# A four-layer graph network on one core: the first graph layer's projection and factors placed earlier, linear maps and their norms joined

### Which function is being tuned?

```python
# network 0: three attention layers
for l in range(3):
    h = z @ W[l]
    e = leaky_relu((h @ a_src[l])[src] + (h @ a_dst[l])[dst], 0.2)
    p = exp(e - segment_max(e, dst)[dst])
    z = segment_sum((p / segment_sum(p, dst)[dst])[:, None] * h[src], dst) + b[l]
    z = relu((z - mean(z, 0)) * rsqrt(var(z, 0) + EPS))
x = layernorm(x + z)
# network 1: two graph convolutions with column norms
h = batchnorm(x, g_in, be_in)
h = relu(batchnorm(gcn_conv(h, w1, b1), g1, be1))      # 128 -> 256 columns
h = relu(batchnorm(gcn_conv(h, w2, b2), g2, be2))
x = layernorm(x + h)
# network 2: three relations, four heads (not touched); x = layernorm(x + ...)
# network 3: attention over edges, then
y = batchnorm(out @ wo + bo + x, g1, be1)
h = gelu(y @ w1 + b1) @ w2 + b2
x = layernorm(x + batchnorm(h + y, g2, be2))
```

### What was edited?

In the preparation, x is turned to columns, and the first attention layer's projection is computed into a buffer that lives until that layer's end. The softmax of the relation weights is issued earlier. At the count stage's end, behind the last move of counts, the engines form the factors, the target addends and the first three sets of values, and split two of them (the low half of the second in the layer's phase). The first layer's phase then starts at its sums; its counts are loaded into two other staging slots, without the wait for the last stores, which VectorE and SyncE take later. The buffers that are shared are placed at the right side of the on-chip memory, values and target addends in the rooms of the one-hot tiles. The last clean-up of semaphores between the count stage and layer 0 goes.

A new phase, `linear_norm`, replaces three linear maps with the column norms behind them: statistics are taken tile by tile behind the moves out of the accumulators, and with two outputs the first one's norm is applied while the second's map runs.

```diff
@@ prepare @@
             @block.scalar
...
+                act.wait_ge(keys_ready, 2)
+                for n in range(7):
+                    w = min(4 * P, N - 4 * P * n)
+                    act.wait_ge(xturned, min(4 * n + 4, NB))
+                    act.activation(K.zT[:, 4 * P * n:4 * P * n + w], K.ps[:, x_bank(n), 0:w], ACT.Copy).then_inc(xmoved, 1)
                 act.wait_ge(relw_ready, 1)
                 act.activation(K.relw[:, 3:6], K.relw[:, 0:3], ACT.Exp).then_inc(relw_exp, 1)
+                clear(K.total[:].rearrange("p a h d -> p (a h d)"))
+                for n, (b0, b1) in enumerate(TRIPLES):
+                    act.wait_ge(proj, b1)
+                    act.activation(K.hx[:, b0:b1, 0:D + 2], K.ps[0:P, 5 + n % 3, 0:(b1 - b0) * (D + 2)]
+                                   .rearrange("p (b f) -> p b f", f=D + 2), ACT.Copy).then_inc(projv, 1)
...
             @block.tensor
...
+                for b in range(NB):
+                    if b % 4 == 0 and b >= 12:
+                        pe.wait_ge(xmoved, b // 4 - 2)
+                    pe.transpose(K.ps[:, x_bank(b // 4), b % 4 * P:b % 4 * P + P], K.x[:, b], K.ident[0:P, 0:P]
+                                 ).then_inc(xturned, 1)
                 pe.wait_ge(filled, 27)
...
+                pe.wait_ge(wext_ready, 1)
+                pe.wait_ge(rows_ready, 1)
+                pe.wait_ge(xmoved, 7)
+                for n, (b0, b1) in enumerate(TRIPLES):
+                    if n >= 3:
+                        pe.wait_ge(projv, n - 2)
+                    for b in range(b0, b1):
+                        pe.matmul(K.ps[0:P, 5 + n % 3, (b - b0) * (D + 2):(b - b0 + 1) * (D + 2)], K.zT[:, P * b:P * b + P],
+                                  K.wext[:, 0, 0:D + 2], start=True, stop=True).then_inc(proj, 1)
                 pe.wait_ge(based, 1)
...
@@ count_edges @@
+                pool.wait_ge(Q.mx, 2)
+                pool.partition_all_reduce(Q.gmax[:, 1], Q.gmax[:, 0], P, bass.bass_isa.ReduceOp.max).then_inc(Q.mxr, 1)
...
             @block.vector
...
-                for bank in range(0, 7, 2):
-                    v.tensor_copy(*columns_of(v, bank))
+                link = Chain(v, Q.own)
+                v.wait_ge(still, 1)
+                Q.factors(v, link, projected=True)
+                Q.values(v, 0)
+                Q.addends(v, link)
+                Q.values(v, 1)
+                Q.low(v, 0)
+                Q.values(v, 2)
...
             @block.tensor
...
+                pe.wait_ge(taken, NB * (P // DG) + OHS)
+                pe.sem_inc(still, 1)
                 add_up(NB, 0, own=False)
-                for n in range(NB):
-                    if n == 4 * OHS:
+                for m in range(7):
+                    w = min(500, N - 500 * m)
+                    if m == OHS:
                         pe.wait_ge(moved, 5 * NB + 2)
-                    pe.transpose(K.ps[:, n // 4, (n % 4) * P:(n % 4 + 1) * P], K.x[:, n], K.ident[0:P, 0:P]
-                                 ).then_inc(turned, 1)
+                    pe.matmul(K.ps[0:P, m, 0:w], K.wext[:, 0, D + 1:D + 2].to_broadcast([D, P]),
+                              K.zT[:, 500 * m:500 * m + w], start=True, stop=True).then_inc(Q.adp, 1)
             @block.scalar
...
                 move_total(NB, 0)
-                for bank in range(1, 7, 2):
-                    act.activation(*columns_of(act, bank), ACT.Copy)
+                Q.exp_of_sources(act)
+                for m in range(7):
+                    n = min(4, NB - 4 * m)
+                    act.wait_ge(Q.adp, m + 1)
+                    act.activation(ad[:, 4 * m:4 * m + n, 0:P], K.ps[0:P, m, 0:n * P].rearrange("p (b c) -> p b c", c=P),
+                                   ACT.Copy).then_inc(Q.adt, 1)
+                Q.high(act, 0)
+                Q.exp_of_addends(act)
+                Q.high(act, 1)
...
-def layer_one(nc, K, S, tag, k, counts, bias, degree=False, behind_stores=False):
+def layer_one(nc, K, S, tag, k, counts, bias, degree=False, early=False):
     F, AHEAD = D + 2, 3
-    VALUES_AFTER, LOW_AFTER = {1: 2, 5: 3, 10: 4}, {3: 1, 8: 2, 13: 3, 18: 4}
-    HIGH_AFTER = {1: 1, 4: 2, 9: 3, 14: 4}
+    if early:
+        VALUES_AFTER, LOW_AFTER, HIGH_AFTER = {5: 3, 10: 4}, {6: 2, 11: 3, 16: 4}, {2: 2, 8: 3, 13: 4}
+    else:
+        VALUES_AFTER, LOW_AFTER, HIGH_AFTER = {1: 2, 5: 3, 10: 4}, {3: 1, 8: 2, 13: 3, 18: 4}, {1: 1, 4: 2, 9: 3, 14: 4}
...
-        hx = sb("hx", [P, NB, D + 8], F32)
-        Q = Scores(sb, lambda n: S(tag + "_" + n), 1, F, hx, 5)
-        ad = sb("ad", [P, NB, P], F32)
-        if behind_stores:
+        if early:
+            Q = Scores(sb, lambda n: S(tag + "_" + n), 1, F, K.hx, 3, like=K.first)
+            ad = K.lo_room[:].bitcast(F32)[:, 0:NB * P].rearrange("p (b c) -> p b c", c=P)
+        else:
+            Q = Scores(sb, lambda n: S(tag + "_" + n), 1, F, sb("hx", [P, NB, D + 8], F32), 5)
+            ad = sb("ad", [P, NB, P], F32)
+        if early:
             room = K.stage[:].rearrange("p a r h d -> p (a r h d)")
-            ct = room[:, 0:125 * PAD].rearrange("p (c b s d) -> p c b s d", c=5, b=5, s=5)
-            sel = room[0:P, 125 * PAD:175 * PAD].rearrange("p (s a b d) -> p s a b d", s=5, a=2, b=5)
-            tmp = room[0:P, 175 * PAD:175 * PAD + 10 * F].bitcast(F32).rearrange("p (b f) -> p b f", f=F)
+            ct = room[:, R * NB * PAD:R * NB * PAD + 125 * PAD].rearrange("p (c b s d) -> p c b s d", c=5, b=5, s=5)
+            sel = room[0:P, 0:50 * PAD].rearrange("p (s a b d) -> p s a b d", s=5, a=2, b=5)
+            tmp = room[0:P, 50 * PAD:50 * PAD + 10 * F].bitcast(F32).rearrange("p (b f) -> p b f", f=F)
...
             @block.sync
             def _(sp):
-                if behind_stores:
-                    sp.wait_ge(K.stored, 64 * NB + 64 * STAGES)
                 for c in range(5):
                     sp.dma_start(ct[:, c], counts[:, 0:5, 5 * c:5 * c + 5]).then_inc(landed[c], 16)
+                if early:
+                    sp.wait_ge(K.stored, 64 * NB + 64 * STAGES)
             @block.scalar
...
-                Q.move_and_exp(act, K)
...
+                if early:
+                    act.sem_inc(Q.part, 2)
+                else:
...
             @block.vector
...
-                Q.factors(v, link)
-                Q.values(v, 0)
-                Q.addends(v, link)
-                Q.values(v, 1)
-                Q.low(v, 0)
+                if early:
+                    v.sem_inc(Q.vals_ready, 12)
+                    v.sem_inc(Q.ready, 1)
+                    Q.low(v, 1)
+                    v.wait_ge(K.stored, 64 * NB + 64 * STAGES)
...
             @block.tensor
...
-                Q.project(pe, K, k)
...
+                if not early:
+                    Q.project(pe, K, k)
...
+def linear_norm(nc, K, S, tag, outs):
+    HALF = 1700
+    steps = [(o, m) for o in range(len(outs)) for m in range(7)]
+    cols = lambda m: slice(500 * m, min(500 * m + 500, N))
+    by_act = outs[0][3] is None
+    with ExitStack() as ctx:
+        sb = lambda name, shape, dt: ctx.enter_context(nc.sbuf_tensor(tag + name, shape, dt))
+        st = sb("st", [D, len(outs), 7, 6], F32)
+        mv = sb("mv", [D, len(outs), 2], F32)
+        sc = sb("sc", [D, len(outs), 2], F32)
+        done, taken, own, known, rstd, ready = (S(tag + "_" + n) for n in (
+            "done", "taken", "own", "known", "rstd", "ready"))
+        def drained(n):
+            o, m = steps[n]
+            return outs[o][0][:, cols(m)], K.ps[:, n % 8, 0:cols(m).stop - 500 * m]
+        with nc.Block() as block:
+            @block.tensor
+            def _(pe):
+                for n, (o, m) in enumerate(steps):
+                    if n >= 8:
+                        pe.wait_ge(taken, n - 7)
+                    terms = outs[o][1]
+                    for i, (wt, src) in enumerate(terms):
+                        ins = pe.matmul(drained(n)[1], wt, src[:, cols(m)], start=(i == 0), stop=(i == len(terms) - 1))
+                    ins.then_inc(done, 1)
+            @block.scalar
+            def _(act):
+                def root(o):
+                    act.wait_ge(known, o + 1)
+                    act.activation(mv[:, o, 1:2], mv[:, o, 1:2], ACT.Sqrt).then_inc(rstd, 1)
+                def second_half(o):
+                    act.wait_ge(ready, o + 1)
+                    dst = outs[o][0]
+                    act.activation(dst[:, HALF:N], dst[:, HALF:N], ACT.Relu if outs[o][6] else ACT.Identity,
+                                   bias=sc[:, o, 1:2], scale=sc[:, o, 0:1])
+                if by_act:
+                    for n, (o, m) in enumerate(steps):
+                        act.wait_ge(done, n + 1)
+                        dst, got = drained(n)
+                        act.activation(dst, got, ACT.Identity, bias=outs[o][2]).then_inc(taken, 1)
+                        if o > 0 and m == 2:
+                            root(o - 1)
+                        if o > 0 and m == 4:
```

(143 more changed lines are left out.)

28 lines of the change are left out of this document (18 added, 10 removed).

### Where does the old version spend its time?

How to read it: one execution, slowest core, us unless ns; L and a number is a source line. 1 busy time by engine, 2 the same in 40 slices (tenths; PEclk the granted TensorE clock), 3 DMA queues, 4 the chain that set the end, 5 groups by cost and what they waited for, 6 DMA issues and landing times. The chain is left out here.

```text
span 2506.9 us, 89069 instructions
## 1 busy us (share of the span) xinstructions
PE 2111.8 (84%) x34009; PEld 1858.4 (74%) x34009; DVE 2052.8 (82%) x4459; ACT 1779.4 (71%) x3000; POOL 123.7 (5%) x158
## 2 busy tenths in 40 slices
PE   4999999799799799496957998879998899969845
PEld 3655555699699699395947888879997899959823
DVE  7999999788788787616169999999999999975864
ACT  6999999766666666302048999789997999927622
POOL 2111111000000000000000000000000000001500
PEclk8999999999899899698988999999999899989967
DMA  4355555543342342282812333223321333125200
GB/s 109 157 209 209 209 209 209 199 133 104 96 142 92 106 139 84 76 252 68 261 66 63 105 103 87 68 89 97 114 83 48 100 105 102 43 77 162 91 0 26
DMA packets 178870, 294.07 MB, mean 117 GB/s; under 512 B 6384, under 2 KB 158835, under 8 KB 178591
## 3 DMA queue, kind: packets, MB, share of 16 engines
q1 hardware_dynamic: 177802, 288.86, 34.8%
q0 software_dynamic: 800, 1.26, 0.2%
HBM read 205.62 MB, written 84.47 MB: 116 GB/s over the span
## 5 line engine op out<-in xcount | busy, mean ns | idle before, releaser
L1184 ACT ACTIVATE relmsk<-relad,relthr 125x625 bf16 (+1 forms) x1080 | 770.8, 807 | 19.2 <-DVE relsel L1241 18.5
L1391 PE MATMUL ps<-relmv,relsel 125*128 125x66 f16 x15000 | 739.4, 197 | 32.0 <-DVE relsel L1241 26.6
L1391 PEld LDWEIGHTS ps<-relmv,relsel 125*128 125x128 f16 x15000 | 687.5, 101 | 50.3 <-DVE relsel L1241 29.1
L1395 PE MATMUL ps<-relmv,relct 125*128 125x132 f16 x3750 | 545.9, 230 | 1.8 <-issue 1.8
L1241 DVE TENSOR_TENSOR relsel<-relmsk,relct 125x1920 f16<-125x1920 bf16 (+1 forms) x375 | 416.4, 1110 | 11.7 <-ACT relmsk L1184 11.7
L1236 DVE SCALAR_TENSOR_TENSOR relsel<-relad,relthr,relct 125x625 f16<-125x625 f16 (+1 forms) x420 | 364.8, 877 | 7.8 <-DVE relnum L1270 5.5
L453 ACT ACTIVATE stage<-ps 125x375 f32 x625 | 314.1, 604 | 37.7 <-PE ps L393 33.5
L346 DVE TENSOR_SCALAR col<-iota_col,window_col 125x376 bf16<-125x376 f16 x1250 | 309.8, 317 | 3.5 <-PE ps L393 3.5
L393 PE MATMUL ps<-col,lo 125*125 125x375 bf16 x1250 | 289.7, 344 | 17.8 <-DVE col L346 17.5
L1395 PEld LDWEIGHTS ps<-relmv,relct 125*128 125x128 f16 x3750 | 247.2, 99 | 2.0 <-issue 2.0
L393 PEld LDWEIGHTS ps<-col,lo 125*125 125x125 bf16 x1250 | 136.6, 139 | 144.2 <-DVE col L346 141.4
(11 more groups left out here) (479 smaller groups left out, 2787.6 us busy)
## 6 DMA issues: line engine op xcount, KB each, us to landing
counts<-stage SPq DMA_DIRECT2D x75, 800.0 KB, 4.8
ct<-counts_all SPq DMA_DIRECT2D x75, 800.0 KB, 4.6
relct<-counts SPq DMA_DIRECT2D x75, 800.0 KB, 4.9
counts_all<-total SPq DMA_DIRECT2D x25, 800.0 KB, 7.3
stage<-counts_all SPq DMA_DIRECT2D x25, 800.0 KB, 4.4
g1ct<-counts_all SPq DMA_DIRECT2D x25, 800.0 KB, 4.6
g2ct<-counts_all SPq DMA_DIRECT2D x25, 800.0 KB, 4.6
relad<-ad_rows SPq DMA_DIRECT2D x12, 1250.0 KB
```

The costliest lines, as they stand in the source:

```text
L1184: act.activation(msk[:, s % 5, n, :, 0:P], ad[:, bass.ds(g % 2, 1), h] .rearrange("p a (b d) -> p (a b) d", d=PAD)[:, :, 0:P], ACT.Relu, b ...
L1391: pe.matmul(K.ps[:, b, 2 * h * F:2 * (h + 1) * F], sel[:, s % 5, h, b], vs[:, (h * 2 + p) * 2 * F:(h * 2 + p + 1) * 2 * F], start=False, s ...
L1395: ins = pe.matmul(K.ps[:, b, 0:2 * HF].rearrange("p (h a f) -> p h a f", h=H, a=2)[:, :, 1], ct[0:P, s // 5, b, s % 5], vs[:, (4 + p) * HF ...
```

### How fast was the old version?

| | |
|---|---|
| measured time, median | 2509.31 us |
| profiled execution | 2508.73 us |
| its span | 2506.9 us |
| TensorE, matmuls | 2111.8 us busy (84%) |
| VectorE | 2052.8 us busy (82%) |
| ScalarE | 1779.4 us busy (71%) |
| GpSimd | 123.7 us busy (5%) |
| mean granted TensorE clock | 0.929 |

### Did it help?

About level: a run takes 0.35% less time than it did.

With the change the kernel takes 2500.18 us (median of 7 runs, 2497.57 to 2500.89) against 2508.34 us before in the same runs: ratio 0.9965, 95% interval 0.9956 to 0.9975, some 8 us where 20 were forecast. The profiled execution took 2500.23 us, its span 2498.1 us against 2506.9 us.

What follows compares the result with a forecast made beforehand. The 25.95 us gap before layer 0's first accumulating matmul was taken as bound by a serial chain, not an engine's throughput. Terms: -7 - 2 + 2 - 9 - 3.5 - 0.7 = -20.2 us, so 2489 us, range 2480 to 2498.

Steps and rivals of the forecast that it cites:

- the largest single term: Map of two outputs: first norm runs under the second's matmuls, with most of the second's statistics; about 9 us less.
- the first graph layer: Layer 0: 7 us off the gap before its first accumulating matmul, and an estimated 2 us off group 0.
- The step that failed: Last totals to layer 0's first accumulating matmul: projection out, factors earlier, 25.95 us to some 19 us, 7 us less.
- The first load of counts: Gap before layer 0: listed in the some 19 us that stay, beside VectorE's chain, a phase boundary and one split.
- the preparation: Before the count stage: 7.38 us of projections fit only in part into TensorE's 6.23 us of idleness; 2 us added.
- Group 0: Layer 0's first group: one set of values and one or two splits less on VectorE, an estimated 2 us less.
- The joined map of two outputs: Linear map with two norms: 7.33 + 3.77 minus some 2 us of extra ScalarE work, about 9 us less.
- The last network's two norms: Last map, paced by TensorE: statistics hide but for the last tile, 3.5 us; map before, paced by VectorE: 0.7 us.
- The strongest way to the other side: Projection, copies and moved buffers hold up window transposes and count stage by 6%, 27 us; kernel ends at 2516; slower 0.02.

### Why was the prediction wrong?

The forecast was 2489 us, 20 us faster, with 2480 as the fast end and 2498 as the slow one; the kernel took 2500.18 us, 8 us faster. The direction was right, and so was the largest single term; the first graph layer was not.

Below, the stretch is the time from ScalarE's fourth move of the last block's totals, at the count stage's end, to the first graph layer's first accumulating matmul: 28.55 us before, 29.33 us with the change.

- **The main cause: the reduction over partitions on GpSimd came onto the path, and it starts some 5.7 us behind the additions that it follows.** The step that failed said that without the projection the way from the last totals on TensorE to layer 0's first matmul is VectorE's chain, a phase boundary and one load, some 19 us in place of 25.95 us, so 7 us go; it had no term for GpSimd. That engine adds the last diagonal of the counts with plain additions, and between these and the reduction a change of its configuration stands in its queue. Before, the change came at 460.5 while the projection ran, and the reduction started 0.13 us after its input at 469.39. With the change the input was ready at 457.91, GpSimd ended its additions at 458.60 and reconfigured, and the reduction started at 464.25, 5.65 us later; the way from the last totals took 26.25 us. With the last additions moved to VectorE alone, GpSimd reconfigured 16 us early, the reduction started 0.13 us after its input, the stretch fell from 29.33 to 22.58 us (the way from the last totals to 19.62 us, near the forecast's 19, though 2.78 us of it are still a wait for the load), and the kernel took 2491.48 us, ratio 0.9935 (0.9909 to 0.9961) against 0.9965 for the change. With the loop's last step merely written out behind the loop the gap stayed, at 5.77 us, so leaving the loop is not the cause. What GpSimd does in the gap no row shows; that it is the change of configuration is read from where the event stands. The Trainium skill, "GPSIMD Engine Reference", section "2.1 Instruction dispatch", states that the first call to a freshly loaded kernel on this engine pays about 6 us with no instruction of its own in the profile. The traces agree with that rule, with 5.65 and 5.77 us.
- **The first load of counts became a wait.** The forecast named the load among what stays but gave it no time of its own: 25.95 us less the projection's 7.38 us is already 18.57 us, and in the 25.95 us the load had been free, issued at 465.65 and used at 476.27 behind the factors. With the factors done ahead of the phase, it is issued at the phase's start and VectorE waits 3.40 us for it. Issued at the count stage's end, together with the written-out last step, it cost nothing there, and the stretch went from 29.33 to 25.76 us, with TensorE's last totals at the same granted clock (0.50). But once GpSimd was out of the way, SyncE's 9.40 us of issuing behind the last stores held the phase boundary, and the stretch with everything together was 24.20 us. Moving the diagonal and both early loads together thus gave no more than the diagonal alone, 2489.95 against 2491.48 us with spreads of 2.9 and 3.9 us.
- **The layer began later.** The forecast took its way up at TensorE's last totals, 451.84, and allowed 2 us for the preparation; these totals came at 454.06. Of the 2.22 us, 0.72 come from the preparation, 1.02 from the count stage, and the rest from TensorE, which sits idle behind its loop for 3.60 us (3.11 before). That the preparation cost 0.72 us and not 2 is in part luck, as the forecast had no clock in it: the window transposes started 2.69 us after their edges were ready, but straight behind 8.62 us of projections they ran at a granted clock of 1.00 (2.4 GHz), in 2.49 us; before, behind 6.23 us of idleness, they took 4.29 us at 0.50 to 0.60.
- **Group 0**, the first fifth of layer 0's sums, was to gain 2 us from the values and splits taken out of it, and gained 1.1. Further 1.9 us were lost behind it, by the column norm of the next network. In two places there TensorE ran at a lower granted clock than before: five transposes at the layer's end took 1.30 us at 0.50 (1.2 GHz) against 0.75 us at 1.00 (2.4 GHz), both behind 3.2 us of idleness, and the next projection took 8.34 us at 0.68 against 7.71 us at 0.74, behind 6.72 and 6.35 us of idleness. That makes 1.2 of the 1.9 us; why the clock was lower wasn't tried.
- **The joined map of two outputs** was right in mechanism: 27.87 us became 18.80 us, -9.07 for a forecast of -9, and the first output's norm runs under the second's matmuls. That the size fits so well is in part luck: the first norm, which also clips at zero, had taken 8.31 us up to the second's statistics (1150.64 to 1158.95) and not the 7.33 us of the norm that the forecast measured, and some 3.0 us came back (8.31 + 3.77 - 9.07) where it allowed 2. With the joined norms alone the kernel took 2497.77 us, ratio 0.9965, which is the ratio of the whole change: they are its entire measured gain.
- **The last network's two norms** were mis-sized: -1.71 us for the last map and +0.08 us for the output map, for forecasts of -3.5 and -0.7. The statistics did hide, but ScalarE's table load of 1.28 us, which had run under the statistics at the old norm's start (2420.64, with the variance done at 2425.01), now starts after the variance; the forecast had no term for it. With a root issued at the phase's start the wait from variance to root fell from 1.38 to 0.10 us, the two terms became -2.99 and -1.19 us, and the kernel took 3.2 us less than the same kernel without it, 2491.94 against 2495.19 us; the runs' spread is larger than that, so the wait is what shows it. The Trainium skill, "ScalarE: Activation LUTs", section "What ACT_TABLE_LOAD costs", gives 1283 ns for the load and a drain of some 1380 ns beside it. The load agrees; no drain is to be seen here, where the engine had been idle and the wait with the load was 1.38 us in all, and the measurement decides.

The strongest way to the other side that the forecast named, a count stage held up by 6% (27 us), did not come: from its start to the fourth total it took 398.78 us against 397.76.

### What carries over to other kernels?

Work that is taken out of a serial stretch uncovers what ran beside it: before the stretch is priced, list what every engine and queue did under the part that goes, its reconfigurations, table loads and transfers too, and ask when each could start without it. An engine that alternates between kinds of instructions should do the switch where it waits anyway; here moving four small additions to another engine brought the column norm behind network 0 forward by 6.9 us, where the whole relocation around them had put it back by 3.3 us. A stretch of a few microseconds is compared between executions at the same granted clock; here it was 1.1 to 1.2 us shorter where six transposes ahead of GpSimd's additions ran at 2.4 GHz and not at 1.2 GHz. Moving a load earlier helps only if its issue doesn't then hold the boundary it was to cross.

### What did the runs show of the hardware?

- A change of configuration stands in GpSimd's queue between plain additions and the reduction over partitions, and the reduction starts 5.48 to 5.90 us after the additions in all four kernels where it directly follows them; where 16 us lie between, it starts 0.13 us after its input. A step of the additions that follows another step has the same event ahead of it and loses nothing (457.0, additions from 457.05).
- TensorE's last six transposes of totals, always behind 3.1 to 3.6 us of idleness, took 1.01 us at a granted clock of 1.00 (2.4 GHz) in four of the profiled executions and 1.79 to 1.80 us at 0.50 (1.2 GHz) in the other four. The length of the idleness alone doesn't tell which: 3.54 us came ahead of 1.00 in one and 3.49 us ahead of 0.50 in another.
- The same five loads of 800 KB each took SyncE 4.27 us to issue behind landed stores before the change, 4.53 to 5.22 us at the phase's start where nothing waits for the stores, and 8.96 to 9.40 us right behind the last stores.
- The stage of network 2, which no kernel here changes, took from 928.7 us (the diagonal alone on VectorE) to 934.8 us (the early loads) from the row norm before it to the one behind it in the profiled executions, 934.3 before and 931.7 with the change. Differences of a few microseconds between kernels are therefore read here from the stretch where they arise, and the whole times only confirm them.
